# A graph-attention and mixture-of-experts kernel: more table columns picked by TensorE, in two 12-bit parts and in pairs

**Profiler page.** How to read it: one execution, slowest core, us unless ns; L and a number is a source line. 1 busy time by engine, 2 the same in 40 slices (tenths; PEclk the granted TensorE clock), 3 DMA queues, 4 the chain that set the end, 5 groups by cost and what they waited for, 6 DMA issues and landing times. The chain is left out here.

```text
span 2842.2 us, 27608 instructions
## 1 busy us (share of the span) xinstructions
PE 1804.7 (63%) x8123; PEld 1372.5 (48%) x8123; DVE 1877.2 (66%) x3724; ACT 672.6 (24%) x1410; POOL 1800.8 (63%) x1835
## 2 busy tenths in 40 slices
PE   4721622355655455666637189999999999996325
PEld 2411101244434342433426167777777777775314
DVE  7787877998887887776745226364635444557727
ACT  6710001133322231312315121211222121210013
POOL 0000777777777777777527677777777777777260
PEclk9855865677777777888865599999999999999657
DMA  5121224667666675756665312122222122227227
GB/s 159 49 19 45 63 52 130 204 208 253 219 213 202 204 237 169 247 177 234 208 223 141 95 42 59 41 49 45 46 45 56 38 52 45 58 45 226 77 61 246
DMA packets 202217, 354.06 MB, mean 125 GB/s; under 512 B 55663, under 2 KB 160166, under 8 KB 192566
## 3 DMA queue, kind: packets, MB, share of 16 engines
q1 hardware_dynamic: 94895, 195.34, 20.0%
q0 software_dynamic: 71472, 121.57, 17.9%
q10 hardware_dynamic: 35770, 36.28, 3.8%
HBM read 180.90 MB, written 171.59 MB: 124 GB/s over the span
## 5 line engine op out<-in xcount | busy, mean ns | idle before, releaser
L589 POOL DMA_INDIRECT at_ring<-table,e_col x816 | 779.1, 955 | 248.7 <-issue 248.7
L1981 POOL DMA_INDIRECT at_ring<-table,at_idx x693 | 682.0, 984 | 211.1 <-issue 211.1
L2073 PE MATMUL at_psS<-at_ring,at_hot 128*128 128x260 f32 x1584 | 440.0, 441 | 93.3 <-DVEq L2179 86.1
L2073 PEld LDWEIGHTS at_psS<-at_ring,at_hot 128*128 128x128 f32 x1584 | 321.5, 219 | 203.2 <-issue 80.7
L1426 PE MATMUL ffn_psH<-xnT,late_space 128*128 x896 | 352.3, 551 | 36.0 <-ACT late_space L1464 27.4
L1493 DVE TENSOR_TENSOR late_space<-ffn_psY,ffn_b 128x256 f32<-128x256 f32 x196 | 83.1, 424 | 399.6 <-PE ffn_psY L1437 399.4
L2095 ACT ACTIVATE at_ring<-at_psS 128x520 f32<-128x520 f32 (+1 forms) x432 | 237.7, 567 | 455.5 <-PE at_psS L2073 455.5
L1437 PE MATMUL ffn_psY<-late_space 128*128 128x256 f32 x1568 | 343.0, 379 | 0.0
L1426 PEld LDWEIGHTS ffn_psH<-xnT,late_space 128*128 128x128 f32 x896 | 274.1, 310 | 104.4 <-ACT late_space L1464 35.9
L1437 PEld LDWEIGHTS ffn_psY<-late_space 128*128 128x128 f32 x1568 | 297.4, 190 | 44.5 <-issue 3.9
L815 PE MATMUL pick_rows<-pick_table,late_space 128*128 128x272 bf16 x1872 | 237.2, 282 | 77.5 <-DVE late_space L852 77.5
(11 more groups left out here) (396 smaller groups left out, 2507.2 us busy)
## 6 DMA issues: line engine op xcount, KB each, us to landing
at_sums<-at_ring SPq DMA_DIRECT2D x72, 1452.0 KB, 6.0
products<-late_space ACTq DMA_DIRECT2D x28, 896.0 KB, 4.2
at_ring<-table,e_col POOLq DMA_INDIRECT x915, 2.9
at_sums<-at_ring SPq DMA_DIRECT2D x16, 768.0 KB, 3.3
late_space<-products SPq DMA_DIRECT2D x24, 512.0 KB, 8.5
at_ring<-table,at_idx POOLq DMA_INDIRECT x693, 3.0
late_space<-products SPq DMA_DIRECT2D x24, 384.0 KB, 8.1
table<-np_rows SPq DMA_DIRECT2D x7, 910.0 KB, 4.2
```

The lines of the kernel that those rows point to most:

```text
L589: g.indirect_dma_start(self.ring[z][:, k, 0:TW], None, self.table, bass.IndirectOffsetOnAxis(ap=self.runs.col[:, u * U + k:u * U + k + 1], ...
L1981: g.indirect_dma_start(self.ring[z][:, k, 0:self.TW], None, self.table, bass.IndirectOffsetOnAxis(ap=self.idx[:, z, k:k + 1], axis=0)).the ...
L2073: last = pe.matmul(self.psS[at % 2][:, k - lo, 0:TW], self.hot[:, b, k, :], rows[:, b * self.SUB + k, 0:TW], start=True, stop=True)
```

**Old kernel.**

- median of 3 runs: 2846.1 us (2843.15 to 2848.42)
- profiled execution, its own time: 2843.91 us
- its span: 2842.2 us
- mean granted TensorE clock: 0.807
- PE busy / DVE busy / POOL busy: 1804.7 / 1877.2 / 1800.8 us
- PE, DVE, POOL busy from 1880 to 2020 us (140 us, clock 1.00): 130.81 / 72.16 / 106.17 us
- the same from 2620 to 2660 us (40 us, clock 0.83): 20.80 / 34.52 / 20.27 us

**Task.**

```python
# N = 6250 nodes of 256 features, 100000 edges sorted by dst
x = x + gat_1(layernorm(x), edges)            # 4 heads x 64 features
x = x + moe(layernorm(x), edges)
# moe: a second graph attention with D = 16 features (4 heads x 4 experts) gives the gates
h = (x @ W_gat).reshape(M, 4, 4)
e = leaky_relu(a_src[src] + a_dst[dst], 0.2)
alpha = softmax of e over the edges of one dst
agg = segment_sum(h[src] * alpha, dst)
scores = layernorm(agg).reshape(M, 4, 4).mean(1)
top2 of scores -> softmax -> g
out = sum over 4 experts of g[e] * (gelu(x @ W1[e] + b1[e]) @ W2[e] + b2[e])   # 256 -> 512 -> 256
```

**Modification.** 256 columns are picked (16 of each of units 1 to 14, 8 more of unit 14, 24 of unit 15) and 768 gathered, where 208 and 816 were. The table of picks is two parts of 12 bits in float32r, in two groups of 25 tiles: 4 matmuls of 400 columns for each picked column in place of 9 of 272. TensorE picks two columns after every second hidden step and after tiles 4 and 7 of the products; in a round 32 columns in place of 24. VectorE's work on a unit is cut at the exponentials into `scores` and `weigh`, at other places of a round than before; ScalarE takes the exponentials after an expert's activations and not between them. The products' buffer is single, stored in two halves, and the DRAM tensors of the products and of the middle x have each partition's data together. The repaired sums are no longer put back before the end rows are gathered: they go into a zeroed DRAM tensor by a patch index, come back in one load, and replace the gathered rows under a mask in the gates. The first loads of the mix stand one unit earlier in SyncE's program: behind the store of unit 11, ahead of that of unit 12.

```diff
 
...
+        do(v.scalar_tensor_tensor(out=next_row, in0=lane, scalar=x.T - 1.0 / P, in1=next_row,
+                                  op0=ALU.mult, op1=ALU.add))
+        do(v.tensor_copy(x.patch_idx[:, :], next_row))
 
...
+        self.patches = nc.dram_tensor(f"{tag}_patches", [P * runs.T, width], F32, kind="Internal").ap()
...
+        sp.dma_start(self.patches.rearrange("(p t) w -> p (t w)", p=P),
+                     self.seed[:, :, :].rearrange("p j h -> p (j h)")[:, 0:self.runs.T * self.patches.shape[1]])\
+            .then_inc(self.s_zero, 16)
...
+    def weigh(self, v, u):
+        U, D, F, q = self.U, self.D, self.F, self.q
+        rows = self.ring[u % self.RING]
+        q.eng = v
         v.wait_ge(self.s_exp, u + 2)
...
-    COLS, SPAN, BANKS, ROUND = 4, 17, 2, 24
-    PER_UNIT, MORE, LAST = 12, 8, 32
-    BESIDE = ((0,), (1, 2), (3,), (4, 5))
-
-    def __init__(self, nc, ctx, q, runs, rows, att_dram, spare, kept, codes, c, D, unit):
+    COLS, SPAN, BANKS, ROUND = 4, 25, 2, 32
+    PER_UNIT, MORE, LAST = 16, 8, 24
+
+    def __init__(self, nc, ctx, q, runs, rows, att_dram, kept, codes, c, D, unit):
...
+        self.table = sb("table", [P, 2, self.G, S * D], F32R)
+        self.hot = [sb(f"hot{z}", [P, self.G, self.COLS * P], F32R) for z in range(2)]
+        self.prod, self.tile = sb("prod", [P, 2, D, S]), sb("tile", [P, n])
...
-        for part in range(3):
-            do(v.tensor_copy(self.table[:, part, :, :, :], rest))
-            if part < 2:
-                do(v.tensor_tensor(rest, rest, self.table[:, part, :, :, :], ALU.subtract))
+        do(v.tensor_scalar(high.bitcast(I32), whole.bitcast(I32), -(1 << HALF_BITS), None, ALU.bitwise_and))
+        q.step(v.tensor_copy(self.table[:, 0, :, :].rearrange("p g n -> p (g n)"), high))
+        q.step(v.tensor_tensor(self.table[:, 1, :, :].rearrange("p g n -> p (g n)"), whole, high, ALU.subtract))
+        q.wait()
...
 
         G, per = self.G, self.ROUND // self.COLS
-        pe.wait_ge(self.s_hot, r * (per * G) + (i + 1) * G)
-        self.nodes(pe, self.codes[0], r * P + (i + 1) // per * P, (i + 1) % per)
-        for k in range(self.COLS):
+        i, half = divmod(slot, 2)
+        if half == 0:
+            pe.wait_ge(self.s_hot, r * (per * G) + (i + 1) * G)
+            self.nodes(pe, r * P + (i + 1) // per * P, (i + 1) % per)
+        for k in range(2 * half, 2 * half + 2):
             self.column(pe, k, i % 2, k, r * self.ROUND + (i * self.COLS + k + 1))
 
     def column(self, pe, n, z, k, kept):
         S, G, D = self.SPAN, self.G, self.D
         pe.wait_ge(self.s_kept, kept)
         for g in range(G):
-            for part in range(3):
+            for part in range(2):
                 last = pe.matmul(self.ps_rows[n % self.BANKS][:, 0:S * D], self.hot[z][:, g, k * P:(k + 1) * P],
-                                 self.table[:, part, g, :, :], start=(g == 0 and part == 0),
-                                 stop=(g == G - 1 and part == 2))
+                                 self.table[:, part, g, :], start=(g == 0 and part == 0), stop=(g == G - 1 and part == 1))
         last.then_inc(self.s_out, 1)
...
-    def vector(self, v, att, chunk):
+    def vector(self, v, att, slot):
 
         q, S, D = self.q, self.SPAN, self.D
         q.eng = v
-        if chunk + 1 < self.chunks:
-            self.hots(v, chunk + 1)
+        chunk, half = divmod(slot, 2)
         u, first, many, i = self.chunk[chunk]
         rows = att.ring[u % att.RING]
-        if i == 0 and u >= att.RING:
-            v.wait_ge(att.s_stored[u % att.RING], 16 * (u // att.RING))
         tiles = self.c["iota16"][:, 0:S].unsqueeze(1).to_broadcast([P, D, S])
-        for k in range(self.COLS):
-            n = chunk * self.COLS + k
+        for k in range(2):
+            n = slot * 2 + k
             v.wait_ge(self.s_out, n + 1)
-            v.scalar_tensor_tensor(out=self.prod[:, k % 2, :, :], in0=tiles, scalar=self.tile[:, n:n + 1],
+            v.scalar_tensor_tensor(out=self.prod[:, k, :, :], in0=tiles, scalar=self.tile[:, n:n + 1],
                                    in1=self.ps_rows[n % self.BANKS][:, 0:S * D].rearrange("p (d s) -> p d s", d=D),
                                    op0=ALU.is_equal, op1=ALU.mult).then_inc(self.s_kept, 1)
-            if k % 2:
-                at = first + i * self.COLS + k - 1
-                v.wait_ge(self.s_kept, self.BANKS + n + 1)
-                q.step(v.tensor_reduce(rows[:, at:at + 2, 0:D], self.prod[:, :, :, :], AX_X, ALU.add))
-                q.wait()
-        if (i + 1) * self.COLS == many:
-            space = self.prod.rearrange("p k d s -> p (k d s)")[:, 0:many * D]
+        if half == 0 and chunk + 1 < self.chunks:
+            self.hots(v, chunk + 1)
+        at = first + i * self.COLS + 2 * half
+        if i == 0 and half == 0 and u >= att.RING:
...
+    def patch(self, g):
+
+        g.wait_ge(self.s_fixed, 1)
+        g.indirect_dma_start(self.patches, bass.IndirectOffsetOnAxis(ap=self.runs.patch_idx[:, 0:1], axis=0),
+                             self.part[:, :], None, bounds_check=self.patches.shape[0] - 1, oob_is_err=False)\
+            .then_inc(self.s_put, 16)
+
+    def mend(self, sp):
+
+        sp.wait_ge(self.s_put, 16)
+        sp.dma_start(self.mended, self.patches.rearrange("(p t) w -> p t w", p=P)).then_inc(self.s_mended, 16)
...
+        self.products = nc.dram_tensor("products", [self.rounds, P, E, self.BT, DIM], F32, kind="Internal").ap()
...
+                    if f % 2:
+                        between(r)
 
             def product(e):
...
+                for lo, hi in self.HALVES:
+                    for t in range(lo, hi):
+                        n = e * BT + t
+                        pe.wait_ge(self.s_prod, r * (E * BT) + (n + 1))
+                        for f in range(FT):
+                            last = pe.matmul(self.psY[n % 2][:, 0:self.DIM], self.hid[:, e % 2, f, t * P:(t + 1) * P],
+                                             self.w2[:, e * FT + f, :], start=(f == 0), stop=(f == FT - 1))
+                        last.then_inc(self.s_y, 1)
+                    between(r)
...
-                    if f == FT // 2:
-                        beside(r, e)
...
             def store(e):
-                a.wait_ge(self.s_prod, r * (E * BT) + ((e + 1) * BT + 2))
-                a.dma_start(self.products[e, bass.ds(r * (BT * P), BT * P), :].rearrange("(t p) d -> p t d", p=P),
-                            self.prod[:, e % 2, :, :]).then_inc(self.s_kept[e % 2], 16)
+                for (lo, hi), s_kept in zip(self.HALVES, self.s_kept):
+                    a.wait_ge(self.s_prod, r * (E * BT) + (e * BT + hi + 2))
+                    a.dma_start(self.products[bass.ds(r, 1), :, e, lo:hi, :].rearrange("o p t d -> (o p) t d"),
+                                self.prod[:, lo:hi, :]).then_inc(s_kept, 16)
 
             activate(0)
             for e in range(E):
                 if e + 1 < E:
                     activate(e + 1)
+                beside(r, e)
                 store(e)
...
-            eng.dma_start(self.ring[z][:, lo:hi, e, :],
-                          self.products[e, (i * BATCH + lo) * P:(i * BATCH + hi) * P, :].rearrange("(t p) d -> p t d", p=P))\
-                .then_inc(self.s_ring[z][half], 16)
+            eng.dma_start(self.ring[z][:, lo:hi, e, :], self.products[i, :, e, lo:hi, :]).then_inc(self.s_ring[z][half], 16)
...
+        mended, there = self.mended[:, at, :], top.unsqueeze(2)
+        v.wait_ge(self.s_mended, 16)
+        do(v.tensor_scalar(there, mended[:, :, W:W + 1], 0.0, None, ALU.is_gt))
         for b in self.parts[part]:
             v.wait_ge(self.s_acc[b], 16 * BATCH)
+        do(v.copy_predicated(acc, there.bitcast(I32).to_broadcast([P, T, acc.shape[2]]), mended))
         far, high, den = self_rows[:, :, W:W + HEADS], acc[:, :, W + HEADS:W + 2 * HEADS], acc[:, :, W:W + HEADS]
...
-                        att.sync(sp, lambda: mix.begin(sp, ffn), ffn.rounds * 2 - 1)
+                        att.sync(sp, lambda: mix.begin(sp, ffn), ffn.rounds * 2 - 2)
+                        col.mend(sp)
...
-                        col.fix(g)
+                        col.bring_tails(g)
                         for t in range(T):
+                            if t == 2 * BATCH:
+                                col.patch(g)
                             col.bring(g, t)
...
+                        slots = iter(range(2 * pick.chunks))
+
+                        def picked(many=1):
+                            for _ in range(many):
+                                pick.vector(v, att, next(slots))
+
+                        def hidden(before=None, between=None):
+                            if before:
+                                before()
+                            picked()
+                            if between:
+                                between()
+                            picked()
+
+                        def products(r, e):
```

(149 more changed lines are left out.)

75 lines of the change are left out of this document (49 added, 26 removed).

**Forecast.** TensorE was taken to bound the loop, its round falling from 134 to about 126 us. The terms summed as 2846 - 45 - 8 + 1 + 3 = 2797, named as 2795 us, range 2768 to 2825.

**After the run.** Run time went down by 2.2%.

The kernel takes 2781.96 us (median of 8 runs, 2780.01 to 2787.43) where it took 2845.7: a ratio of 0.9779, 95% interval 0.9768 to 0.979. The profiled execution has a span of 2779.2 us (before 2842.2).

A forecast was written before the change was run, and what follows sets the result against it.

The forecast's parts named there:

- TensorE sets the loop, not the gathers: Loop over experts: TensorE bounds a round of 134 us, with GpSimd's 108 gathers just behind at 135 us, 120 after.
- Where the round's time went: TensorE's round: picks 27 to 23 us, broadcasts one more, most waits (5.5 VectorE, 3.2 ScalarE) gone; about 126 us.
- float32r streams like bf16: TensorE's picks: a matmul of 400 columns assumed at 0.18 us, 0.72 a picked column, 32 columns 23 us against 27.
- the rival of two cycles a column: TensorE's picks: float32r takes 44 us a round, round some 147, time near 2925 us; chance of slower 0.15.
- The loads ahead of unit 12's store: Behind the loop: store waits about 42 us behind 13.8 MB of loads, then 40 gathers 50 and the unit 12: 107 us.
- VectorE's own path: Stretch from the mix's first loads to the last unit's store: VectorE's path would be some 95 us, against 107.
- The loop: Seven rounds of about 126 us give 53 us, but the first loads of the mix move up by 44 only.
- The stretch behind it: First loads of the mix to last unit's store: 107 us, as long as before (108.5); the store gains 45.
- The repair: From the last unit's store to the first end row: 18.1 us before, about 10 after, minus 8.
- The sort: In the sort, the patch index adds some 3 us.
- The mask with the patch: The mask, which replaces gathered rows in the gates, adds 1 us.

**Why the prediction was right.**

The main cause of the 64 us is that TensorE's rounds in the loop over experts became shorter: 133.6 us (the first 143.2) fell to between 126.3 and 128.0, 55 us in all seven, of which 48 arrive at the first loads behind the loop. The rest is the repair of the end rows, taken off the path (11 us by the trace; it wasn't run alone), and a stretch behind the loop shorter by 5 us. The prediction named the first two with 44 and 8, and gave the third 1 to 2.

**TensorE sets the loop, not the gathers.** Right, and shown from both sides: 48 gathers taken out of the kernel before left its time at 2844.5 us for 2844.7, and 48 put into the changed kernel cost 26 us, of which the loop lost 3.6. Behind the shorter loop 816 gathers are too many: GpSimd issued them without a pause until 2646 us, and the last unit was stored at 2655 us and not at 2628. The change needs both halves: the fewer gathers are worth nothing in the long round, and without them all the rest of the change is worth 38 us and not 64.

**Where the round's time went.** The prediction took 3 us off the picks (27 to 23, one back for broadcasts) and the rest off the waits, for a round of 126. Measured by the chain of waits: picks with broadcasts 27.3 to 25.4, waits 8.6 to 3.0. So three quarters of the gain of such a round is waits. Each part is needed: with the picks in lumps behind the products a round took 134.2 us and the kernel 2824.65; with the exponentials back between the activations 136.4 and 2843.16; with the picks from three bf16 parts 136.7 and 2845.84. These come to 43, 61 and 64 us, far more together than the change's 64, since each alone is enough to bring the round back to where it was. The places tried for the exponentials weren't those of the kernel before, where they cost 3.2 us of waits a round.

**float32r streams like bf16.** This was an assumption, and the rival of two cycles a column (a time near 2925 us) hung on it. The trace bears the assumption out: four matmuls of 400 columns took 0.73 to 0.75 us with the granted clock at 1.00, about 0.18 us each, 2.2 columns a nanosecond; a bf16 matmul of 272 columns took 0.126 us in the kernel before and 0.116 in the changed one with three bf16 parts, 2.2 and 2.3 a nanosecond; and float32, 448 columns in 0.76 us, 0.6. The Trainium skill, "FP8 and Floating Point Precision", "TensorE Precision Notes", says that true FP32 takes four passes; the trace agrees: its rates for the cheaper types and for float32 differ by a factor of 3.7 to 4.

**The loads ahead of unit 12's store.** Right in mechanism: the store landed 41 us after the loads were issued (42 forecast), GpSimd idled 30.7 us, its 40 gathers took 50, and the last unit stored 104 us after the loads (107 forecast, 108.5 before). Putting the loads behind that store alone gave 2769.6 us, 12 less. The last unit's store then came 14 us earlier, bound by VectorE's own path: 104 - 14 = 90 us, where the prediction had put that path at 95.

**The 15 us that the sum missed.** The terms came to 2797 us, 15 more than measured. Nearly 8 of them lie before the last unit's store, which gained 52.7 us and not 45.

- *The loop, 4 us.* The prediction let 53 us of seven shorter rounds become 44, because in the old order the loads came before the last picks. Measured, the rounds gave 55.2, and that this is near 53 is luck: the six later ones gave 38.6, where 126 us a round would have been 46, and the first gave 16.6, where it would have been the same 8 as in the others. There TensorE had waited 6.9 us for an exponential of ScalarE that itself waited for VectorE's preparation of the attention; with the exponentials moved, that wait is gone. The loop begins 0.9 us earlier. The loads' place took back 8.0: before, they were issued 5.9 us ahead of the loop's end, after, 2.1 us behind it.
- *The stretch behind it, 3 us.* The prediction's own terms, 42 for the store, 50 for the gathers and 12 for the unit, make 104 and not the 107 that it wrote. Measured: 41.1, 49.6 and 13.3, which is 104.0.
- *The repair, 3 us.* From the last unit's store to the first end row it takes 7.3 us and not about 10.
- *The sort, 3 us.* The new small operations for the patch index took VectorE 1.9 us (1077.7 to 1079.6 us), but no loss was left at the end of that stage: a step of VectorE that had begun at 1442.5 us begins at 1441.1.

The mask with the patch was put at 1 us, and half a microsecond was lost between the first end row and the end. So the mechanism held. The terms that are left erred in one direction, to too long a time, and each by no more than 4 us.

**The loads themselves.** In their stretch the 16 DMA engines moved 328 GB/s in the kernel before and 386 after, fully busy in both (columns: window, its length, PE, PEld, DVE, ACT, POOL busy, granted clock, DMA share, GB/s):

```profile
2575.00:2610.00 35.00, 16.39 (x131) 12.76 (x132) 30.34 (x69) 0.60 (x1) 26.75 (x28) 0.80 1.09 328
```

```profile
2524.00:2563.00 39.00, 9.14 (x40) 7.46 (x40) 37.48 (x94) 1.20 (x2) 7.63 (x9) 0.68 1.00 386
```

The new DRAM layout puts each partition's rows of an expert together, 3 to 4 KB in place of 1 KB, and the middle x in still longer pieces. That GpSimd gathered beside the loads before (26.75 us of 35) and hardly after isn't the reason: with the loads put behind unit 12's store, gathers and loads ran together again (21.99 us busy of 29), at 380 GB/s. The layout's part of the time was not run by itself, and the prediction left it out; that it shortened the wait for unit 12's store isn't shown. The Trainium skill, "DMA: Bandwidth & Descriptors", "Why small descriptors are slow", has a fixed overhead per packet; the direction agrees.

**What to carry to other kernels.**

Where one engine sets the pace and another feeds it through one or two buffers, count the waits beside the busy time: here the picks in pairs and the moved exponentials took 5.6 us of waits out of a round, the cheaper matmuls 1.9 us of work. Time every round and not one alone: the first one gave 16.6 us and the others 5.6 to 7.3. Ask of an engine that is nearly as busy as the slowest one twice, in the loop and behind it: it can have slack in the loop and still set the end. And before moving a block of loads up in a queue, look for the small store behind it that somebody waits for: it cost 12 us here.

**What the runs showed of the hardware.**

float32r matmuls of 400 columns ran at about bf16's rate per column, 0.18 us each, about a quarter of float32's time per column.

A short idle stretch of TensorE in mid-loop is sometimes followed by a slower clock, between the levels of 1.2 and 2.4 GHz on average. With the exponentials back between the activations, idle stretches of 2.8 and 6.3 us were each followed by 5 us at a granted clock of 0.68 and 0.64, which cost 1.7 and 2.0 us. In the changed kernel TensorE has one and the same wait of 3.0 us in six rounds. Behind three of them the 16 records of the products took 5.25 to 5.41 us at 0.68 to 0.70, and behind the other three 3.72 us at 1.00. That is the difference between rounds of 128.0 and of 126.3 us, so the length of the wait alone doesn't tell. One of each (columns as above, the clock third from the right):

```profile
1826.62:1832.03 5.41, 5.41 (x19) 4.36 (x20) 0.70 (x2) 0.00 (x0) 4.03 (x5) 0.68 0.08 8
2082.52:2086.24 3.72, 3.72 (x19) 3.21 (x20) 0.70 (x2) 0.00 (x0) 2.83 (x3) 1.00 0.09 8
```

Loads from DRAM in packets of 3 KB and more moved 380 to 386 GB/s, with gathers beside them or without, where packets of 1 KB moved 328.
